# Token write moved behind the low halves of x, and W2 by halves of its inner dimension, in the expert stage of a graph and mixture-of-experts layer

## The chip, the cores and the metric

The kernel runs on one core of a Trainium2 chip. Its engines run side by side and meet at semaphores only: TensorE (PE, with its weight loads as PEld), VectorE (DVE), ScalarE (ACT), GpSimd (POOL), and SyncE (SP), which here issues transfers. The metric is the device time of one execution in microseconds (us), the median of several runs. One further execution was profiled; its rows are what this document reads.

## The reference

The layer takes 6250 nodes of 512 features and 100000 edges. A graph convolution and a linear attention over the normalised features are added to x, and then a mixture of eight experts with a top-2 router:

```python
router_logits = jnp.einsum('bsd,de->bse', x, Wg)
top_logits, top_idx = jax.lax.top_k(router_logits, TOP_K)
top_w = jax.nn.softmax(top_logits, axis=-1)
combine = jnp.sum(jax.nn.one_hot(top_idx, E, dtype=x.dtype) * top_w[..., None], axis=-2)
...
for e in range(E):
    h = jax.nn.silu(xt @ W1[e]) @ W2[e]
    out = out + cw[:, e:e + 1] * h
```

W1[e] is 512 x 256 and W2[e] is 256 x 512. The result of the experts is added to the features that went into the layer norm ahead of them.

## The kernel before

The kernel has stages one behind another: edges and attention products, the mix, the routing, and the experts, which alone the change touches. The routing has written each token's row once for each of its two experts into `sorted_rows`, sorted by expert. A row has 512 normalised features and four columns of metadata: the token's number, which of its two experts this is, and the difference of the two router logits. The stage works on pairs of 128-row tiles; an expert has several pairs, numbered g through all experts, 53 in all.

What one pair does, by engine. All products run as three products of high and low parts (`hi`, `lo`) of the operands in a rounded float32, so that ScalarE makes a high part by a copy and VectorE the low part by a subtraction.

- **SP** loads the 256 rows of a pair into `rows` (L802), a single buffer. The load of pair g + 2 waits until TensorE has transposed pair g + 1 out of it (`x_turned`) and VectorE has copied its metadata (`meta_copied`). At the start of an expert SP also loads weights of an expert further on.
- **TensorE** (`pair`, L894) does the W1 products of pair g into `ps_h`, one for each half f of the inner dimension of 256, twelve matmuls each; then `turn_rows(g + 1)`, eight transposes of the next pair into `ps_x`; then the W2 products of pair g, six matmuls of 128 x 512 for each of the two output tiles n, into `ps_y[n]`. `product` (L136) runs over the chunks of the inner dimension and waits ahead of chunk f for `s_lo_set`; a helper has all these matmuls on line L142. W2 into `ps_y[n]` waits for `y_set[n]`, the eviction of the pair before.
- **ScalarE** (`pair`, L929) computes a tanh for the weight (`squashed`), the silu of each half into `s` (L937) and its high part `s_t[0]` (L939), then the high part of the next pair's x (L920), in the first pair of an expert the high parts of the next expert's weights (L927), and last evicts `ps_y[0]` into `y`, scaled by the token's weight (L947). That last step waits for `y_ready`, `y_free` and `weight_set`.
- **VectorE** (`pair`, L993) copies the next pair's metadata (L985), writes this pair's `tokens` (L1000), makes the weight in three small instructions (L1001, L1004, L1007), the low parts of s for both halves (`s_t[1]`, L1010), those of the next x (L980), in the first pair of an expert those of the next expert's weights (L990), and evicts `ps_y[1]` (L1018).
- **GpSimd** (`use_slot`, L865) waits for `tokens_set`, then for each tile n for `y_set[n]`, and adds 128 rows of y to `out` in memory by an indirect transfer whose row numbers are `tokens` (L855). `y` and `tokens` have four slots, two for even experts and two for odd ones. After the two issues it waits until the transfers of the other slot have landed, writes numbers of unused rows into that slot's tokens by an iota (L848), and raises `y_free`: the other slot may be written again. Slots are used by twos, so an expert with an odd number of pairs makes one spare use whose rows go to unused places. At the end of an expert GpSimd waits for the last slot's transfers also.

Each engine runs its instructions in the order written, so a wait holds up all that stands behind it on the same engine.

Of the kernel before, what the change touches and what calls it, by code (L numbers as in the profile page):

```python
# [36 lines left out]
P = 128  # L37
# [91 lines left out]
def turn(pe, out, rows, ident, chunks=C):  # L129

    for c in range(chunks):
        last = pe.transpose(out[:, c * P:(c + 1) * P], rows[:, c * P:(c + 1) * P], ident)  # L132
    return last


def product(pe, out, left, right, chunks=C, ready=None, begun=None):  # L136

    for c in range(chunks):
        if ready:
            ready(c)  # L140
        for a, b in ((1, 0), (0, 1), (0, 0)):
            last = pe.matmul(out, left[a][:, c, :], right[b][:, c, :],  # L142
                             start=c == 0 and a == 1, stop=c == chunks - 1 and a + b == 0)
            if begun is not None and c == 0 and a == 1:
                last.then_inc(begun, 1)
    return last
# [593 lines left out]
def experts(nc, sb_in, ps_in, sem, turns, settle, ident, sorted_rows, bounds, pair_row, pair_mark, raw, raw_loaded,  # L740
# [7 lines left out]
    with scope:  # L748
        sb, ps = sb_in(scope), ps_in(scope)
        FC = FF // P  # L750
        w1_t, w2_t = ([[sb(f"w{m}_{b}{part}", [P, k, n], F32R) for part in ("hi", "lo")] for b in (0, 1)]
                      for m, k, n in ((1, C, FF), (2, FC, D)))
        rows = sb("rows", [P, 2, DW], F32)
        meta = sb("row_meta", [P, 4, 2, META], F32)
        tokens = sb("row_tokens", [P, SLOTS, 2], I32)
# [4 lines left out]
        s_t = [sb(f"s_t{m}", [P, FC, 2 * P], F32R) for m in ("hi", "lo")]  # L760
# [4 lines left out]
        ps_y = [ps(f"ps_y{n}", [P, 512]) for n in (0, 1)]  # L765
# [3 lines left out]
        meta_copied, tokens_set, squashed_set = sem("meta_copied"), sem("tokens_set"), sem("squashed_set")  # L769
# [4 lines left out]
        h_ready, s_set, s_hi_set, s_lo_set = (sem(n) for n in ("h_ready", "s_set", "s_hi_set", "s_lo_set"))  # L774
        y_ready, y_free = sem("y_ready"), sem("y_free")
        y_set = [sem(f"y_set{n}") for n in (0, 1)]
# [5 lines left out]
        def pairs_of_expert(eng, e):  # L782
            return (eng.value_load(bounds[0:1, bass.ds(e, 1)], min_val=0, max_val=PAIRS - 1),
                    eng.value_load(bounds[0:1, bass.ds(e + 1, 1)], min_val=2, max_val=PAIRS))
# [11 lines left out]
        with nc.Block() as block:  # L796
# [90 lines left out]
            @block.tensor  # L887
            def _(pe):
                def turn_rows(g):
                    pe.wait_ge(rows_loaded, 16 * g + 16)  # L890
                    for n in (0, 1):
                        turn(pe, ps_x[n], rows[:, n, :], ident[:, :]).then_inc(x_turned, 1)

                def pair(g, b):  # L894
                    pe.wait_ge(x_lo_set, 2 * g + 2)
                    for f in range(FC):
                        product(pe, ps_h[f][:, 0:2 * P], [w[:, :, f * P:(f + 1) * P] for w in w1_t[b]], x_t
                                ).then_inc(h_ready, 1)
                    turn_rows(g + 1)
                    for n in (0, 1):  # L900
                        pe.wait_ge(y_set[n], g + 1)
                        product(pe, ps_y[n][:, :], [part[:, :, n * P:(n + 1) * P] for part in s_t], w2_t[b], chunks=FC,
                                ready=lambda f: pe.wait_ge(s_lo_set, FC * g + f + 1)).then_inc(y_ready, 1)

                turn_rows(0)
                with pe.Fori(0, NEXP // 2) as j:
                    for b in (0, 1):
                        pe.wait_ge(weights_lo_set, 4 * j + 2 * b + 2)
                        settle(pe)
                        first, end = pairs_of_expert(pe, 2 * j + b)  # L910
                        with pe.Fori(first, end) as g:
                            pair(g, b)
                        pe.matmul(ps_mark[0:2, 0:2], ident[:, 0:2], ident[:, 0:2], start=True, stop=True
                                  ).then_inc(weights_used, 1)
# [54 lines left out]
            @block.vector  # L969
            def _(dve):  # L970
                dve.sem_inc(y_set[0], 1)
                dve.sem_inc(y_set[1], 1)
                skipped = dve.alloc_register("skipped")
                dve.reg_mov(skipped, 0)
                dve.sem_inc(weight_set, 1)

                def low_x(g, n):
                    dve.wait_ge(x_hi_set, 2 * g + n + 1)
                    these = slice(n * P, (n + 1) * P)
                    dve.tensor_tensor(x_t[1][:, :, these], ps_x[n][:, :].rearrange("p (c r) -> p c r", c=C),  # L980
                                      x_t[0][:, :, these].bitcast(F32), ALU.subtract).then_inc(x_lo_set, 1)

                def copy_meta(g, place):
                    dve.wait_ge(rows_loaded, 16 * g + 16)
                    dve.tensor_copy(meta[:, place, :, :], rows[:, :, D:DW]).then_inc(meta_copied, 1)  # L985

                def low_weights(e, b):
                    dve.wait_ge(weights_hi_set, 2 * e + 2)
                    for plain, parts in zip(raw, (w1_t, w2_t)):
                        dve.tensor_tensor(parts[b][1][:, :, :], plain[b][:, :, :], parts[b][0][:, :, :].bitcast(F32),  # L990
                                          ALU.subtract).then_inc(weights_lo_set, 1)

                def pair(g, use, b, following=None):  # L993
                    now = bass.ds(g % 4, 1)
                    copy_meta(g + 1, bass.ds((g + 1) % 4, 1))
                    dve.wait_ge(squashed_set, g + 1)
                    dve.wait_ge(y_set[0], g + 1)
                    dve.wait_ge(y_free, use + 2)
                    dve.wait_ge(meta_copied, g + 1)
                    dve.tensor_copy(tokens[:, bass.ds(use % 2 + 2 * b, 1), :], meta[:, now, :, 0]).then_inc(tokens_set, 1)  # L1000
                    dve.tensor_scalar(side[:, :], meta[:, now, :, 1].rearrange("p a n -> p (a n)"),  # L1001
                                      pair_mark[:, bass.ds(g, 1)], 0.5, ALU.is_equal, ALU.subtract).then_inc(weight_step, 1)
                    dve.wait_ge(weight_step, 2 * g + 1)
                    dve.tensor_tensor(side[:, :], side[:, :], squashed[:, bass.ds(g % 2, 1), :].rearrange("p a n -> p (a n)"),  # L1004
                                      ALU.mult).then_inc(weight_step, 1)
                    dve.wait_ge(weight_step, 2 * g + 2)
                    dve.tensor_scalar(weight[:, :], side[:, :], 0.5, None, ALU.add).then_inc(weight_set, 1)  # L1007
                    for f in range(FC):
                        dve.wait_ge(s_hi_set, FC * g + f + 1)
                        dve.tensor_tensor(s_t[1][:, f, :], s[:, f, :], s_t[0][:, f, :].bitcast(F32), ALU.subtract  # L1010
                                          ).then_inc(s_lo_set, 1)
                    for n in (0, 1):
                        low_x(g + 1, n)
                    if following is not None:
                        low_weights(*following)
                    dve.wait_ge(y_ready, 2 * g + 2)
                    dve.wait_ge(weight_set, g + 2)
                    dve.tensor_scalar(y[:, bass.ds(use % 2 + 2 * b, 1), 1, :].rearrange("p a d -> p (a d)"), ps_y[1][:, :],  # L1018
                                      weight[:, 1:2], None, ALU.mult).then_inc(y_set[1], 1)

                def expert(e, b, following):
                    first, end = pairs_of_expert(dve, e)
                    before = skipped_slots(dve, e, skipped)
                    pair(first, first + before, b, following)
                    with dve.Fori(first + 1, end) as g:
                        pair(g, g + before, b)

                low_weights(0, 0)
                low_x(0, 0)
                low_x(0, 1)  # L1030
                copy_meta(0, 0)
                dve.wait_ge(tokens_set, 2)
                with dve.Fori(0, NEXP // 2 - 1) as j:
                    for b in (0, 1):
                        expert(2 * j + b, b, (2 * j + b + 1, 1 - b))
                expert(NEXP - 2, 0, (NEXP - 1, 1))
                expert(NEXP - 1, 1, None)
# [650 lines left out]
```

## Time and profile before

| | us |
|---|---|
| median of 3 runs | 2313.8 |
| lowest to highest | 2313.48 to 2314.71 |
| the profiled execution, its own time | 2319.8 |
| its span, first to last instruction | 2318.0 |

| engine | busy us | share of the span |
|---|---|---|
| TensorE | 1842.6 | 79% |
| GpSimd | 1283.9 | 55% |
| VectorE | 1282.4 | 55% |
| ScalarE | 554.3 | 24% |

Times in a timeline are from the span's start. The share of an engine is a mean over stages that have different limits; the expert stage begins at about 1780 us. A row of the timeline ends with the idle time of its engine ahead of it and what ended that idle time. The granted clock (PEclk) is that of TensorE as a share of 2.4 GHz.

### The profile page before, as it was taken

Reading aid. Unit: us, or ns where it says so; the run is one execution under the profiler, and the core shown is the slowest. Engines: PE = TensorE matmul, PEld = TensorE weight load, DVE = VectorE, ACT = ScalarE, POOL = GpSimd, SP = SyncE. Lnnn points to the kernel's source line nnn. Section 1 sums busy time; section 2 is a strip of 40 time slices with the busy share of each in tenths; the row PEclk is TensorE's granted clock in tenths of the full one; section 3 lists DMA queues with packets and bytes.
Section 4 is the critical chain, followed back from the end, with each engine's and each line's share of the span. In section 5 each row is a group of like instructions: output and inputs, shape, how many; then the busy total and the mean of one; then the engine's idle time right before and its main releaser. Section 6 shows DMA issues by size and latency. Waiting matters only on the chain. (4 is left out here: it accounts for less than half of the span.)

```text
span 2318.0 us, 41860 instructions
## 1 busy us (share of the span) xinstructions
PE 1842.6 (79%) x9801; PEld 1340.3 (58%) x9802; DVE 1282.4 (55%) x2921; ACT 554.3 (24%) x1147; POOL 1283.9 (55%) x1252
## 2 busy tenths in 40 slices
PE   1860888999999999999997999997931667777786
PEld 1750555555555556566655777776621556666665
DVE  3888344444454555555556999997540334344433
ACT  0644111111111111111112222222620333334332
POOL 0321777777777777777772555555576233333333
PEclk9999999999999999999998999999975889999998
DMA  4406777777777777777773333333377666667665
GB/s 152 137 1 244 236 236 234 232 235 236 232 233 235 236 233 233 232 230 235 236 220 104 109 110 112 113 113 125 153 273 236 122 121 127 129 130 133 112 113 101
DMA packets 166729, 407.62 MB, mean 176 GB/s; under 512 B 22699, under 2 KB 26796, under 8 KB 166702
## 3 DMA queue, kind: packets, MB, share of 16 engines
q0 software_dynamic: 87264, 261.88, 43.6%
q1 hardware_dynamic: 66018, 119.79, 15.3%
q10 hardware_dynamic: 13420, 25.65, 3.0%
q8 instruction: 9, 0.15, 0.0%
q14 instruction: 18, 0.15, 0.0%
HBM read 300.80 MB, written 106.44 MB: 176 GB/s over the span
## 5 line engine op out<-in xcount | busy, mean ns | idle before, releaser
L1499 POOL DMA_INDIRECT gathered<-gather_table,src_now x784 | 749.9, 957 | 288.5 <-issue 275.4
L1533 PE MATMUL ps_sum<-gathered,one_hot 128*128 128x512 f16 x1952 | 460.9, 383 | 75.9 <-DMA gathered<-gather_table,src_now 36.1
L1619 DVE TENSOR_SCALAR one_hot<-iota,tile_start,dst_col 128x128 bf16 x976 | 247.0, 337 | 242.2 <-issue 242.2
L1533 PEld LDWEIGHTS ps_sum<-gathered,one_hot 128*128 x1952 | 176.2, 98 | 320.0 <-issue 138.3
L855 POOL DMA_INDIRECT out<-y,row_tokens x116 | 181.6, 1566 | 313.9 <-ACT y L947 260.6
L1607 DVE TENSOR_TENSOR acc<-acc,ps_sum x245 | 168.6, 688 | 240.6 <-PE ps_sum L1533 238.2
L142 PE MATMUL ps_qv<-w_qkv_thi,xn_tlo 128*128 128x512 f32 x392 | 174.0, 444 | 0.0
L247 POOL TENSOR_TENSOR acc<-proj_t,g 128x512 f32 (+1 forms) x49 | 63.5, 1297 | 168.9 <-DVE g L365 168.9
L142 PE MATMUL ps_qv<-w_qkv_thi,xn_thi 128*128 128x512 f32 x392 | 156.0, 398 | 0.0
L142 PE MATMUL ps_qv<-w_qkv_tlo,xn_thi 128*128 128x512 f32 x392 | 156.0, 398 | 0.0
L491 POOL DMA_INDIRECT sorted_rows<-acc,place x98 | 96.3, 983 | 49.4 <-issue 28.3
L132 PE MATMUL ps_x_e<-ident,rows 128*128 128x128 f32 x432 | 57.8, 278 | 78.1 <-DMA rows<-sorted_rows 78.1
L1018 DVE TENSOR_SCALAR y<-ps_y,weight_e 128x512 f32 x53 | 39.8, 751 | 118.3 <-PE ps_y L142 118.3
L142 PE MATMUL ps_y<-w_0hi,s_tlo 128*128 128x512 f32 x112 | 53.6, 479 | 60.2 <-DVE s_tlo L1010 60.2
L1000 DVE CAST row_tokens<-row_meta x53 | 9.0, 170 | 165.2 <-POOL row_tokens L848 154.6
L142 PE MATMUL ps_y<-w_1hi,s_tlo 128*128 128x512 f32 x100 | 49.8, 498 | 60.3 <-DVE s_tlo L1010 60.3
L132 PEld LDWEIGHTS ps_x_e<-ident,rows 128*128 128x128 f32 x432 | 49.9, 144 | 78.3 <-DMA rows<-sorted_rows 78.3
L1581 ACT ACTIVATE q<-ps_qv 128x512 f32<-128x512 f32 x49 | 29.3, 597 | 273.6 <-PE ps_qv L142 273.6
L142 PEld LDWEIGHTS ps_qv<-w_qkv_thi,xn_tlo 128*128 128x128 f32 x392 | 75.2, 192 | 29.6 <-DVE xn_tlo L1634 5.8
L142 PE MATMUL ps_k<-w_qkv_thi,xn_tlo 128*128 128x512 f32 x196 | 86.3, 441 | 0.0
L1588 ACT COPY v<-ps_qv 128x512 f32<-128x512 f32 x49 | 28.7, 586 | 239.7 <-PE ps_qv L142 239.7
L142 PEld LDWEIGHTS ps_qv<-w_qkv_thi,xn_thi 128*128 128x128 f32 x392 | 74.6, 190 | 17.5
(313 smaller groups left out, 4252.5 us busy)
## 6 DMA issues: line engine op xcount, KB each, us to landing
rows<-sorted_rows SPq DMA_DIRECT2D x55, 516.0 KB, 4.7
gathered<-gather_table,src_now POOLq DMA_INDIRECT x784, 3.8
q_rows<-q ACTq DMA_DIRECT2D x49, 256.0 KB, 3.7
proj_rows<-q_rows SPq DMA_DIRECT2D x49, 256.0 KB, 2.7
out<-acc SPq DMA_DIRECT2D x49, 256.0 KB, 2.0
x_rows_b<-in_x SPq DMA_DIRECT2D x48, 256.0 KB
proj_t<-in_x SPq DMA_DIRECT2D x48, 256.0 KB, 2.9
acc<-in_x ACTq DMA_DIRECT2D x6, 1792.0 KB, 16.7
```

The source lines that it names most:

```text
L132: last = pe.transpose(out[:, c * P:(c + 1) * P], rows[:, c * P:(c + 1) * P], ident)
L142: last = pe.matmul(out, left[a][:, c, :], right[b][:, c, :], start=c == 0 and a == 1, stop=c == chunks - 1 and a + b == 0)
L247: pool.tensor_tensor(acc[:, t, 0:D], x_rows[b][:, :], g[b % 2][:, :], ALU.add).then_inc(x2_set, 1)
L491: pool.indirect_dma_start(sorted_rows, bass.IndirectOffsetOnAxis(place[:, t, n:n + 1], 0), acc[:, t, :], None).then_inc(scattered, 16)
L855: pool.indirect_dma_start(out, bass.IndirectOffsetOnAxis(tokens[:, slot, n:n + 1], 0), y[:, slot, n, :], None, compute_op=ALU.add).then_in ...
L1018: dve.tensor_scalar(y[:, bass.ds(use % 2 + 2 * b, 1), 1, :].rearrange("p a d -> p (a d)"), ps_y[1][:, :], weight[:, 1:2], None, ALU.mult). ...
L1499: pool.indirect_dma_start(ring[:, g, e, :, :].rearrange("p a d -> p (a d)"), None, table, bass.IndirectOffsetOnAxis(src_now[b][:, g * GE + ...
L1533: last = pe.matmul(ps_sum[:, half, :], one_hot[:, half, e, :], ring[:, g, e, part, :], start=e == 0 and part == 0, stop=e == GE - 1 and pa ...
L1581: act.activation(q[:, :], ps_qv[:, :], ACT.Relu).then_inc(q_set, 1)
L1588: act.copy(v[:, :], ps_qv[:, :]).then_inc(v_set, 1)
L1607: dve.tensor_tensor(acc[:, window, 0:D], acc[:, window, 0:D], ps_sum[:, before % 2, :], ALU.add).then_inc(pair_added, 1)
L1619: last = dve.tensor_scalar(one_hot[:, half, e, :], iota[:, :], start, dst_col[:, bass.ds(at * GE + e, 1)], ALU.add, ALU.is_equal)
```

## The change

VectorE writes a pair's tokens, with the wait for `y_free` that this write needs, no longer ahead of the pair's weight but behind the low parts of the next x (and of weights), next to the eviction of y. ScalarE's own wait for `y_free` ahead of its eviction stays. TensorE's W2 products go through half f = 0 of the inner dimension for both output tiles, then through f = 1 for both, where before they went through both halves for one tile and then for the other.

```diff
--- before.py
+++ after.py
@@ -897,10 +897,16 @@
                         product(pe, ps_h[f][:, 0:2 * P], [w[:, :, f * P:(f + 1) * P] for w in w1_t[b]], x_t
                                 ).then_inc(h_ready, 1)
                     turn_rows(g + 1)
-                    for n in (0, 1):
-                        pe.wait_ge(y_set[n], g + 1)
-                        product(pe, ps_y[n][:, :], [part[:, :, n * P:(n + 1) * P] for part in s_t], w2_t[b], chunks=FC,
-                                ready=lambda f: pe.wait_ge(s_lo_set, FC * g + f + 1)).then_inc(y_ready, 1)
+                    for f in range(FC):
+                        pe.wait_ge(s_lo_set, FC * g + f + 1)
+                        for n in (0, 1):
+                            if f == 0:
+                                pe.wait_ge(y_set[n], g + 1)
+                            for k, m in ((1, 0), (0, 1), (0, 0)):
+                                last = pe.matmul(ps_y[n][:, :], s_t[k][:, f, n * P:(n + 1) * P], w2_t[b][m][:, f, :],
+                                                 start=f == 0 and k == 1, stop=f == FC - 1 and k + m == 0)
+                            if f == FC - 1:
+                                last.then_inc(y_ready, 1)
 
                 turn_rows(0)
                 with pe.Fori(0, NEXP // 2) as j:
@@ -995,9 +1001,7 @@
                     copy_meta(g + 1, bass.ds((g + 1) % 4, 1))
                     dve.wait_ge(squashed_set, g + 1)
                     dve.wait_ge(y_set[0], g + 1)
-                    dve.wait_ge(y_free, use + 2)
                     dve.wait_ge(meta_copied, g + 1)
-                    dve.tensor_copy(tokens[:, bass.ds(use % 2 + 2 * b, 1), :], meta[:, now, :, 0]).then_inc(tokens_set, 1)
                     dve.tensor_scalar(side[:, :], meta[:, now, :, 1].rearrange("p a n -> p (a n)"),
                                       pair_mark[:, bass.ds(g, 1)], 0.5, ALU.is_equal, ALU.subtract).then_inc(weight_step, 1)
                     dve.wait_ge(weight_step, 2 * g + 1)
@@ -1013,6 +1017,8 @@
                         low_x(g + 1, n)
                     if following is not None:
                         low_weights(*following)
+                    dve.wait_ge(y_free, use + 2)
+                    dve.tensor_copy(tokens[:, bass.ds(use % 2 + 2 * b, 1), :], meta[:, now, :, 0]).then_inc(tokens_set, 1)
                     dve.wait_ge(y_ready, 2 * g + 2)
                     dve.wait_ge(weight_set, g + 2)
                     dve.tensor_scalar(y[:, bass.ds(use % 2 + 2 * b, 1), 1, :].rearrange("p a d -> p (a d)"), ps_y[1][:, :],
```

## Rows read from the trace of the kernel before

**Rows 1.** Windows: length, busy PE, PEld, DVE, ACT, POOL, PEclk, DMA share, GB/s.
```profile
1805.00:2312.00 507.00, 392.13 (x2316) 339.65 (x2316) 201.66 (x542) 188.79 (x429) 177.07 (x168) 0.91 0.65 120
...
1000.00:1400.00 400.00, 365.51 (x1718) 250.67 (x1717) 276.84 (x581) 67.77 (x123) 245.62 (x235) 0.97 0.57 175
```

**Rows 2.** Waits from 1800 us on: us in total, times, longest us.
```profile
POOL out L855 <- ACT y L947: 260.6, 46, 13.5
...
DVE row_tokens L1000 <- POOL row_tokens L848: 154.6, 50, 11.3
...
PE ps_y L142 <- DVE s_tlo L1010: 120.5, 53, 12.0
```

**Rows 3.** The chain that ended last, in the last pair: start, us, what.
```profile
2305.99 1.69 PE ps_y L142 x6
...
2308.01 0.70 ACT y L947
```

**Rows 4.** Timeline of VectorE: the first pair, the third, a steady one.
```profile
1804.72 0.17 DVE L1000 CAST row_tokens<-row_meta  x1 [9.69 <-POOLq L863]
...
1820.68 0.17 DVE L985 COPY row_meta<-rows 128x8 f32 x1 [0.46 <-DMA rows<-sorted_rows]
...
1963.84 0.17 DVE L1000 CAST row_tokens<-row_meta  x1 [2.92 <-POOL row_tokens L848]
1964.02 0.23 DVE L1001 TENSOR_SCALAR side_e<-row_meta,pair_mark 128x2 f32 x1
...
1964.72 0.75 DVE L1010 TENSOR_TENSOR s_tlo<-s,s_thi 128x256 fp32r<-128x256 f32 x2
1965.39 1.28 DVE L980 TENSOR_TENSOR x_tlo<-ps_x_e,x_thi 128x512 fp32r<-128x512 f32 x2
...
1972.63 0.17 DVE L1000 CAST row_tokens<-row_meta  x1 [3.29 <-POOL row_tokens L848]
```

**Rows 5.** Timeline of TensorE: second pair's W2 product, then the steady pair.
```profile
1816.15 0.50 PE L142 MATMUL ps_y<-w_0hi,s_tlo 128*128 128x512 f32 x1 [1.56 <-DVE s_tlo L1010]
...
1965.19 0.50 PE L142 MATMUL ps_y<-w_0hi,s_tlo 128*128 128x512 f32 x1 [2.19 <-DVE s_tlo L1010]
...
1968.09 0.28 PE L142 MATMUL ps_h<-x_thi,w_0lo 128*128 128x256 f32 x1
...
1970.90 1.03 PE L132 MATMUL ps_x_e<-ident,rows 128*128 128x128 f32 x8
```

**Rows 6.** Timeline of ScalarE in the steady pair.
```profile
1967.19 0.69 ACT L947 ACTIVATE y<-ps_y,weight_e 128x512 f32 x1 [3.23 <-PE ps_y L142]
...
1971.52 0.41 ACT L939 CAST s_thi<-s 128x256 fp32r<-128x256 f32 x1
```

**Rows 7.** Timeline of GpSimd in the steady pair.
```profile
1968.68 1.56 POOL L855 DMA_INDIRECT out<-y,row_tokens  x1 [5.20 <-ACT y L947]
1970.54 1.56 POOL L855 DMA_INDIRECT out<-y,row_tokens  x1 [0.30 <-issue]
```

**Rows 8.** Timeline of SP's queue in the steady pair.
```profile
1972.98 0.38 SPq L802 DMA_DIRECT2D rows<-sorted_rows  x1
```

**Rows 9.** Landing of the row loads: all, then the one issued in 1870 to 1871 us.
```profile
DMA to landing us min/median/max: 3.5/4.7/7.7
...
rows<-sorted_rows SPq DMA_DIRECT2D x1, 516.0 KB, 5.6
```

**Rows 10.** Windows from token write to token write; columns as in rows 1.
```profile
1963.84:1972.63 8.79, 6.74 (x44) 5.96 (x44) 3.42 (x10) 3.26 (x9) 3.28 (x3) 1.00 0.64 120
...
1917.07:1926.94 9.87, 8.29 (x44) 7.11 (x44) 3.43 (x10) 2.92 (x8) 3.29 (x3) 0.83 0.61 109
1869.69:1888.72 19.03, 7.06 (x46) 5.98 (x46) 3.85 (x11) 5.99 (x12) 6.67 (x7) 0.82 0.79 168
1888.72:1899.45 10.73, 9.16 (x44) 7.77 (x44) 5.68 (x12) 2.59 (x7) 3.28 (x3) 0.69 0.40 52
```

## The prediction

> **What bounds the kernel now.** I read the windows first, to see how long the expert stage is and how full its engines are, then the list of waits of that stage, then the chain that ended last, then the timelines of one pair engine by engine, and last the DMA view.
>
> The stage takes 507 us and no engine fills it: TensorE is busy for 392 us, VectorE for 202, ScalarE for 189, GpSimd for 177 [rows 1]. So something is serial. The waits show a ring [rows 2]: GpSimd's scatter waits 260.6 us for ScalarE's eviction of y (L947), VectorE's token write (L1000) waits 154.6 us for GpSimd's iota (L848), TensorE's W2 product waits 120.5 us for s_lo (L1010). The chain goes the same way round to the last pair: W2 product, eviction, scatter [rows 3].
>
> One pair closes the ring. VectorE writes the tokens at 1963.84, because only then has GpSimd's iota given `y_free`; behind it, in VectorE's order, stand the pair's weight and s_lo (1964.72) [rows 4]; in the next pair ScalarE has s_hi whole at 1971.93, the token write comes at 1972.63 [rows 4, 6]. s_lo releases the W2 product at 1965.19, after TensorE stood idle for 2.19 us [rows 5]. The first six of twelve matmuls give y0, evicted at 1967.19 [rows 6]; GpSimd issues the two scatters at 1968.68 and 1970.54 [rows 7]; the iota follows, and the next token write comes at 1972.63 [rows 4]. The sum is 1.35 + 2.00 + 1.49 + 1.86 + 2.09 = 8.79 us, the window of the pair [rows 10].
>
> From the second pair's W2 product to the last pair's the mean is larger: (2305.99 - 1816.15) / 51 = 9.60 us [rows 3, 5]. Over 51 pairs that is 41.6 us above 8.79. One pair is 19.03 us, an odd expert whose spare use of a slot GpSimd runs by itself: 10.24 more than 8.79 [rows 10]. The other 31.4 are mostly the clock: the granted clock is 0.91 of 507 us, which is 91 us at the lower level of 1.2 GHz. The pair at 1917.07 has 0.83 of 9.87 us, 3.36 us at the lower level, and costs 1.08 more than a steady pair [rows 10]; 91 / 3.36 = 27 such stretches at 1.08 make 29 us.
>
> **The token write.** It goes from ahead of the pair's weights to behind low_x and, in an expert's first pair, behind low_weights. It costs the same 0.17 us. What leaves the ring is the 1.35 us from token to W2 product and the 2.00 us from there to the eviction. What still closes on `y_free` is ScalarE's wait at L945: `y_free` to eviction about 0.36 (an estimate: as long as the token write takes to follow the iota), to scatter 1.49, to the second 1.86, and 2.09 to the next `y_free` as VectorE saw it [rows 4, 6, 7], so about 5.4 us. Behind the moved wait stand the token write, the eviction of y1, and the next pair's copy of the meta columns; GpSimd waits for the tokens only ahead of a scatter that needs y0 anyway. I cost the move at nothing in a steady pair: low_x ends 2.2 us after s_lo begins (1965.39 + 1.28 against 1964.72) [rows 4], well before y1's product is over. If that cover is gone, `y_free` late by one microsecond costs the meta copy and so s_lo one microsecond.
>
> **What is late next.** TensorE's own work without the 2.19 us idle is 8.79 - 2.19 = 6.60 us [rows 5, 10]: 2.90 for W2, 2.81 for W1 (1968.09 to 1970.90), 1.03 for the transposes [rows 5], in all 6.74 when their first fills are counted. But `rows` is one buffer. SP can issue the load of the pair after next only when the transposes have read it: 1970.90 to 1972.98 is 2.08 us [rows 5, 8], and the load lands 3.5, 4.7 or 7.7 us after issue (least, median, most) [rows 9]. Before, this is hidden: 2.08 + 4.7 = 6.8 of 8.79. Afterwards it is longer than TensorE's work. VectorE sees it already at times: 1820.68 is a meta copy that waited 0.46 us for a load [rows 4].
>
> The landing is the unknown. I place its issue 2 us behind the second scatter: W2 begins about 1.2 us after the transposes do, y0 is ready after nine matmuls instead of six and the scatter follows as before, so the second scatter comes 7.2 us after one turn, at the next one. Before it was 2.44 behind [rows 7, 8]. I take 4.9, between the median and the 5.6 of a load beside the weights' transfer [rows 9]; the ends are 3.5 and 5.6. With 0.15 us for the handing over (an estimate: s_lo's first half at about 1965.10 releases W2 at 1965.19 [rows 4, 5]) the period is 2.08 + 4.9 + 0.15 = 7.13. A second ring is as long: landing, 0.15 and 0.17 for the meta copy, 0.70 for the pair's weight, 0.47 to W2, 2.90 and 2.81 to the next transposes, 7.2 [rows 4, 5]. I take **7.2 us** for a pair.
>
> The row shows what the load has to share: in a steady pair of 8.79 us the DMA share is 0.64, over the stage 0.65 [rows 1, 10]. The Trainium skill (DMA: Bandwidth & Descriptors, section Issuing engines are not separate DMA queues) says that transfers started by different engines all run on the same 16 DMA engines and interleave. That speaks against the change: loads and scatters come closer together. By that rule the time would be the crowded case's, 2253 us.
>
> **The product by halves.** The same twelve matmuls, each with its weight load, in another order: no instruction more. y0 is complete after nine instead of six, three matmuls of (2.90 / 12) 0.24 us later, 0.7 us; y1 as before. The eviction of y0 has that slack while the period is 7.2 and the `y_free` ring 5.4. What it buys is time for s_lo's second half, which is wanted 1.4 us behind the first instead of 0.7. ScalarE's second cast ends 1.03 us after the transposes began (1971.52 + 0.41 - 1970.90) [rows 5, 6], so s_lo's second half is ready by about 1.5, and even the old order would want it only near 1.9: I cost the order at nothing but the 0.7 us at the very end.
>
> **The beginning.** The first pair's token write waits 9.69 us for GpSimd's first scatters, until 1804.72, and the W2 products follow [rows 4]. Now only ScalarE's eviction waits there: 1804.72, then 0.7 for it, about 2.0 for the tanh and both halves' silu and cast (a cast is 0.41 [rows 6]), 0.5 for s_lo, so the second pair's W2 product begins at about 1808 instead of 1816.15 [rows 5].
>
> **The sum.** From 1808: 51 periods of 7.2 are 367. The odd expert's spare use is GpSimd's and stays: between 0 and 10.24, of which the slack takes some; 7.5. Seven changes of expert: the weights' split adds 5.68 - 3.42 = 2.26 us to VectorE ahead of the token write [rows 10], and the loads of the weights after next go ahead of a row load; between 0 and 5 each, I take 2.4, 17. Clock: falls follow pairs in which TensorE stands idle a quarter of the time; in a stage where it is busy for 366 of 400 us the clock is 0.97 [rows 1]. I leave seven falls at the changes of expert, at between 1.08 and 8.29 - 6.74 = 1.55 us each [rows 10]; 1.3, so 9. So the last W2 product begins at 1808 + 367 + 7.5 + 17 + 9 = 2208.5 instead of 2305.99, and with the 0.7 the gain is 97 us. The profiled execution's own time is 2319.8 (span 2318.0), which becomes 2223; it stands 6.0 above the median of 2313.8, so **2217 us**.
>
> **Rivals.**
> - TensorE bounds. Loads that miss the scatters land sooner (3.5 at the least), and the period falls to 6.74: 51 x 0.46 = 23 less, 2194. Against it: the meta copy's ring and the median landing.
> - The load is crowded. It lands after 5.6 as beside the weights; the period is 7.83, with the meta ring 7.9, 36 more: 2253. For it: the DMA share of 0.65 becomes 0.8. Against it: scatters have slack and needn't land in the load's stretch.
> - The clock still falls. 27 stretches at 1.55 instead of seven add 31 us: 2248.
> - The wait only moves. `y_free` is late enough that ScalarE's eviction, ahead of the next silu, sets the pair as before: about 2314. It needs a `y_free` ring of 9 us where I count 5.4.
> - Slower: the row load, now first in the ring, queues behind the scatters as it did at the stage's start, 7.7 us [rows 9]. The period is 2.08 + 7.7 + 0.15 = 9.93, 51 x 2.73 = 139 more: 2356. It decides from a landing of 6.9, where the gain of 97 / 51 = 1.9 us a pair is gone. Against it: there scatters without a pause stood ahead, in a steady pair two.
>
> **How the numbers follow.** About 0.2% is what a measurement of this kernel can tell from no change. The forecast has 0.58, with its own range of 2200 to 2236 (landing 4.6 to 5.2, the changes of expert from half to one and a half of my 17); TensorE as bound 0.14, the crowded load 0.15, the clock 0.07: all faster, 0.94 together. The wait that only moves has 0.03 (same), the queueing load 0.03 (slower). From 2190 to 2255 all but about 0.15 is held, the rest lying mostly above.
>
> **What would show it.** After the change the token write should wait little, and the waits of VectorE's meta copy or TensorE's transposes on the load should have grown to about a microsecond a pair; W2 should start within 0.5 us of the transposes' end; the scatters should be about 7.2 us apart; the granted clock of the stage should be above 0.95. I am wrong if ScalarE's eviction waits for `y_free` in most pairs, if loads land after 5.5 us, or if TensorE has no idle time before the transposes.

## The result, and the profile after

| | before | after |
|---|---|---|
| median of 4 runs, us | 2314.26 | 2216.2 |
| lowest to highest | 2313.48 to 2314.87 | 2211.5 to 2218.33 |
| the profiled execution, its own time | 2319.8 | 2214.51 |
| its span | 2318.0 | 2212.8 |

The ratio is 0.9574, with a 95% interval of 0.9556 to 0.9591: faster by 4.3%, 98 us. The forecast was 2217. That the total fell on it hides terms that were off in opposite ways, which the rows show.

The windows of the kernel after, with the columns of [rows 1]: the expert stage, and then one pair after another from W2 product to W2 product.

```profile
1805.00:2205.00 400.00, 357.68 (x2271) 310.20 (x2269) 195.45 (x526) 186.25 (x421) 175.03 (x167) 0.98 0.78 151
...
2033.45:2040.28 6.83, 6.74 (x45) 5.97 (x45) 3.49 (x11) 2.58 (x8) 2.34 (x2) 1.00 0.57 114
2040.28:2048.30 8.02, 6.96 (x45) 5.97 (x45) 3.81 (x11) 4.37 (x10) 4.22 (x5) 1.00 0.84 153
2048.30:2055.18 6.88, 6.75 (x45) 5.97 (x45) 3.42 (x11) 2.57 (x7) 2.39 (x2) 1.00 0.71 127
...
1857.03:1869.86 12.83, 6.74 (x44) 5.96 (x45) 5.73 (x13) 4.79 (x10) 4.58 (x6) 0.95 0.70 125
1869.86:1878.92 9.06, 9.06 (x44) 7.91 (x45) 3.56 (x10) 2.86 (x8) 4.95 (x6) 0.69 0.70 127
```

The stage that took 507 us now takes 400 with the same work. TensorE is busy for 89% of it instead of 77%, and its granted clock is 0.98 instead of 0.91: about 12 us at the lower level by the stretches of the trace (0.98 is rounded), against 91. A steady pair was 8.79 [rows 10]; here pairs come as a short and a long one, 6.83 and 8.02, then 6.88 and (to 2063.21) 8.03. Not the whole stage is as regular: from the second W2 product to the last, single pairs take 6.5 to 9.3 us, the odd expert's apart, and two pairs running take 15.1 us in the median, where 6.83 and 8.02 are 14.85. The last two rows are the odd expert's change: 12.83 + 9.06.

The waits of the kernel after, from 1800 us on, with the columns of [rows 2]:

```profile
DVE row_meta L991 <- DMA rows<-sorted_rows: 83.8, 47, 3.7
...
PE ps_y L906 <- DVE s_tlo L1014: 28.9, 40, 6.1
...
DVE row_tokens L1021 <- POOL row_tokens L848: 20.7, 11, 5.6
ACT y L953 <- POOL row_tokens L848: 17.8, 4, 8.0
```

The token write, which waited 154.6 us for the iota in 50 pairs, waits 20.7 us in 11, and ScalarE's eviction, which kept its wait for `y_free`, waits 17.8 us in 4. In their place stands the row load: VectorE's copy of the metadata waits for it 47 times, 83.8 us in all.

The chain that ended last, over two pairs: start, us, what.

```profile
2033.45 3.06 PE ps_y L906 x12
2036.51 2.81 PE ps_h L142 x24
2039.32 0.89 PE ps_x_e L132 x8
...
2041.34 4.97 DMA rows<-sorted_rows
...
2047.82 0.43 DVE s_tlo L1014
...
2048.30 3.07 PE ps_y L906 x12
```

And VectorE's timeline at the landing of that load:

```profile
2046.50 0.17 DVE L991 COPY row_meta<-rows 128x8 f32 x1 [2.15 <-DMA rows<-sorted_rows]
2046.91 0.46 DVE L1005 TENSOR_SCALAR side_e<-row_meta,pair_mark 128x2 f32 x1 [0.23 <-DVE row_meta L991]
```

This is why the pairs alternate. A load waits for the transposes; its landing releases the metadata copy, the pair's weight and s_lo; these release W2, and behind it in TensorE's order come W1 of the next pair and the transposes of the pair after that, for which the load after next waits. So the chain goes round once in two pairs and passes through one row load: 3.06 + 2.81 + 0.89 for TensorE, 1.13 to the load's issue, 4.97 to its landing, 1.98 from there to W2, 14.85 us, 7.43 a pair. The other pair of the two is TensorE's alone, 6.83. The 0.46 us of the weight's first instruction is not the usual case: of the 53 such instructions of this trace the median takes 0.23, and from a landing for which the copy waited to W2 the median is 1.75 us, as from 2031.70 to 2033.45.

### The profile page after: what moved, and what is told of

It reads as the page before. It is cut to its first block and busy times, and to the rows that moved or that the text cites. A ratio compares the mean times of both kernels' runs of the same rounds, so it can differ in the third digit from the quotient of the medians.

```text
span 2212.8 us, 41830 instructions
## 1 busy us (share of the span) xinstructions
PE 1811.5 (82%) x9799; PEld 1315.8 (59%) x9802; DVE 1283.4 (58%) x2921; ACT 554.9 (25%) x1147; POOL 1282.5 (58%) x1252
## 5 line engine op out<-in xcount | busy, mean ns | idle before, releaser
L1592 ACT ACTIVATE k<-ps_k 128x512 f32<-128x512 f32 x49 | 29.3, 597 | 220.1 <-PE ps_k L142 220.1
L142 PEld LDWEIGHTS ps_qv<-w_qkv_tlo,xn_thi 128*128 128x128 f32 x392 | 74.2, 189 | 15.6
L142 PE MATMUL ps_k<-w_qkv_thi,xn_thi 128*128 128x512 f32 x196 | 77.5, 395 | 0.0
```

Of the source, the lines that this page charges most:

```text
L142: last = pe.matmul(out, left[a][:, c, :], right[b][:, c, :], start=c == 0 and a == 1, stop=c == chunks - 1 and a + b == 0)
```

## The experiments

All ratios are to the kernel before, timed on the same chip in the same job, with 95% intervals. "Halves" is the new order of W2.

**The two parts alone.** `e1` has the token write moved and W2 in the old order; `e2` has the halves and the token write in its old place.

```diff
 # e1, against the kernel after (long lines shortened to ...)
-                    for f in range(FC):
-                        pe.wait_ge(s_lo_set, FC * g + f + 1)
-                        for n in (0, 1):
...
+                    for n in (0, 1):
+                        pe.wait_ge(y_set[n], g + 1)
+                        product(pe, ps_y[n][:, :], ...
 # e2, against the kernel after
+                    dve.wait_ge(y_free, use + 2)
                     dve.wait_ge(meta_copied, g + 1)
+                    dve.tensor_copy(tokens[...], meta[:, now, :, 0]).then_inc(tokens_set, 1)
...
-                    dve.wait_ge(y_free, use + 2)
-                    dve.tensor_copy(tokens[...], meta[:, now, :, 0]).then_inc(tokens_set, 1)
```

> The token write alone is moved; W2 runs as before, both halves for one output tile and then for the other. Theory (all of the gain is the move, since s_lo's second half is ready 0.75 us after the first one starts and the old order wants it 0.7 us after W2 starts, 0.47 later): 2216 us, within 5 of the changed kernel, a ratio to the kernel before of 0.955 to 0.960. Rival (without the halves the W2 product waits in its first tile for the second half of s_lo, some 0.3 us in each pair): 2230 us or more.

> The order by halves alone; the token write stays ahead of the pair's weight. Theory (in the ring of before the eviction of y0 stands behind W2, and nine matmuls instead of six come ahead of it, 0.70 us in each of 53 pairs): slower, 2314 + 37 = 2351 us, a ratio of 1.012 to 1.02. Rival (the order frees something in the ring): no slower than 2314 us.

`e1`: 2207.92 us, ratio 0.9540 (0.9526 to 0.9553). `e2`: 2365.23 us, ratio 1.0222 (1.0208 to 1.0236). So the move is the whole gain, and somewhat more than the 0.955 to 0.960 expected of it; the halves alone make the kernel slower, as the longer ring says. Two windows of `e2`, from W2 to W2:

```profile
2004.39:2013.88 9.49, 6.74 (x44) 5.97 (x44) 3.42 (x11) 3.40 (x8) 3.29 (x3) 0.99 0.57 108
2013.88:2024.86 10.98, 8.23 (x44) 7.09 (x45) 3.42 (x11) 3.40 (x8) 3.29 (x3) 0.85 0.50 97
```

9.49 is the 8.79 of [rows 10] and the 0.70 of three matmuls. The 14 us beyond the expected 2351 fit the clock: the second pair has 0.85 granted and costs 1.49 more. Between the second W2 product and the last, the trace of `e2` has 25 stretches at the lower level, that of the kernel before 21; at 1.49 and at 1.08 [rows 10] these are 37 and 23 us. The move is worth 0.9540, but the whole change 0.9574, which made the halves suspect of costing something in the new kernel too.

**One chip for both.** `e0` is the changed kernel itself, run again twice, and `e1` once more beside it.

> The changed kernel once more, beside the others on their chip. If the order by halves costs nothing, it is at 2208, where the kernel with the token write alone moved was; if the halves cost what the two traces show between them (mean period 7.77 against 7.62 us, 51 times), it is 8 us above that, 2216.

> The token write alone moved, once more, on one chip with the changed kernel: 8 to 9 us below it (ratios of 0.954 and 0.958 were measured on two chips).

> The changed kernel, on one chip with the token write alone: 8 to 9 us above it, a ratio of 0.9575 to 0.958. If the two differ by less than 3 us here, the halves cost nothing after all and two chips differed.

`e0` gave 2221.62 us, ratio 0.9580 (0.9567 to 0.9593), in the first of these jobs. In the second, on one chip, `e1` gave 2207.27, ratio 0.9544 (0.9530 to 0.9558), and `e0` 2216.46, ratio 0.9585 (0.9572 to 0.9598). The halves cost 9 us.

**Where the new chain is.** `e3` takes SP's reading of the row number out of the chain, `e4` the metadata copy out of s_lo's way.

```diff
 # e3
                     with sp.Fori(first, end) as g:
+                        row = row_of(g + 2)
                         sp.wait_ge(x_turned, 2 * g + 4)
...
-                        load(g + 2)
+                        load(row)
 # e4
-                    copy_meta(g + 1, bass.ds((g + 1) % 4, 1))
                     dve.wait_ge(squashed_set, g + 1)
...
                                           ).then_inc(s_lo_set, 1)
+                    copy_meta(g + 1, bass.ds((g + 1) % 4, 1))
                     for n in (0, 1):
                         low_x(g + 1, n)
```

> The changed kernel, and SP reads the row number of its next load ahead of the wait for the transposes, not behind it: some 0.7 us less from the transposes' end to the load's issue. Theory (the chain of the changed kernel goes through one row load in every two pairs: load, meta copy, weight and s_lo, W2, W1, transposes, SP, the next load, 14.9 us): 0.7 / 2 = 0.35 us less a pair, 18 us less, 2198 us. Rival (TensorE is the bound, the load is hidden): 2216 us, no change. Rival (each pair waits for its own load): 0.7 us less a pair until TensorE bounds at 6.74, 2180 us.

> The changed kernel, and VectorE copies the next pair's metadata behind s_lo instead of ahead of the pair's weight, so that s_lo no longer waits for the row load. Theory (the metadata's ring falls away, what remains is transposes, SP, load at 2.08 + 5.0 + 0.15 = 7.2 us against 7.45): 0.2 us less a pair, 10 us less, 2206 us; W2 starts within 0.3 us of the transposes' end in all pairs. Rival (the metadata's wait is in the shadow of TensorE's own wait for the same load): 2216 us, no change.

`e4`: 2206.66 us, ratio 0.9538 (0.9525 to 0.9551). That is 0.0036 to 0.0047 below the three ratios of the changed kernel, 8 to 11 us, as expected: the metadata's way from the load to s_lo was in the chain.

In `e4` half of the pairs take 7.15 us or less from W2 to W2, where the median of the kernel after is 7.62: what is left is the ring of transposes, SP and load, for which the expectation had 7.2.

`e3`: 2210.3 us, ratio 0.9548 (0.9529 to 0.9566), 6 to 9 us below the changed kernel instead of 18. None of its theories had it, and its interval reaches into that of the first measurement of the changed kernel (0.9556 to 0.9591), so that even this gain is barely clear of the noise. The landing of the row loads from 1806 to 2160 us (least, median and most, us after issue) tells why so little came. The kernel after:

```profile
DMA to landing us min/median/max: 3.6/5.0/6.1
```

And `e3`:

```profile
DMA to landing us min/median/max: 3.6/5.6/7.3
```

The load is issued 0.7 us earlier behind the transposes and takes 0.6 us longer. The time to landing did not move along with the issue: something holds the load's end.

**What holds it.** In `e6` and `e8` the second of the two scatters of each pair is left out, in `e8` with the early row number also.

```diff
                         if sets is not None:
                             pool.wait_ge(y_set[n], sets)
                             settle(pool)
+                            if n == 1:
+                                continue
...
-                    pool.reg_add(landed[slot], landed[slot], 32)
+                    pool.reg_add(landed[slot], landed[slot], 16)
```

> The changed kernel, and GpSimd scatters only the first of the two output tiles of each pair; the second tile's rows are left out of the output, so its time says only what the second scatter costs the rest. Theory (row loads share the DMA engines with the scatters, that is why they land after 5.0 us and not after the 3.5 to 3.8 they take when the scatters have drained): landing of about 3.9, the two-pair chain 1.1 shorter, 0.55 us less a pair, 28 us less, 2188 us. Rival (the landing is the load's own 516 KB): landing stays at 5.0 and the time within 5 us of the changed kernel.

> Half the scatter as in e6, its output lacking the second tile of each pair, and SP reads the row number early as in e3. In e3 the load was issued 0.73 us earlier after the transposes (1.45 against 2.19) and landed after 5.6 us instead of 5.0, so that little was gained. Theory (the scatter holds the load's end where it is; with half the scatter the earlier issue is worth its 0.7 / 2 a pair until TensorE's 6.6 to 6.7 bounds): 10 us or more below e6, 2178 us. Rival (the earlier issue is worth nothing for another reason, such as the load's own queue): the same time as e6.

`e6`: 2179.34 us, ratio 0.9398 (0.9384 to 0.9411), 42 us below the changed kernel on its chip where 28 were expected. `e8`: 2178.32 us, ratio 0.9393 (0.9381 to 0.9406), the same as `e6`; the 10 us expected between them did not come. The stage in `e6` (the columns of [rows 1]):

```profile
1806.00:2164.00 358.00, 346.16 (x2258) 307.06 (x2258) 196.06 (x522) 183.56 (x420) 92.57 (x113) 0.99 0.61 128
```

TensorE is busy for 346 of 358 us: it bounds already, so next to nothing was left for `e8` to gain, and the two times decide nothing about the early issue. The loads on the chain of `e6` landed mostly after 3.7 to 3.9 us, such as 3.81 for the one issued at 1816.34, about as its theory had it; those on the chain of the kernel after took 4.7 to 6.1. What `e8` does show is the landing of a load issued as early as in `e3`, with half the scatter beside it:

```profile
DMA to landing us min/median/max: 3.7/4.6/5.3
```

4.6 instead of 5.6 us, and again some 0.8 more than in `e6`, where the load is issued 0.7 us later behind the transposes. So the row loads are held by the scatters, and with half of them gone the pairs come down to nearly the 6.74 us that TensorE needs [rows 10]. Not all of the 42 us need be the landing: half the scatter also shortens the `y_free` ring, and VectorE and ScalarE wait 9 us for the iota in the stage of `e6` where they wait 34 in the kernel after. The two are not separated.

**Why the halves cost.** In `e9` the halves are off, and GpSimd's first scatter waits for both evictions.

```diff
                         if sets is not None:
+                            if n == 0:
+                                pool.wait_ge(y_set[1], sets)
+                                settle(pool)
                             pool.wait_ge(y_set[n], sets)
```

> The token write alone moved, W2 in the old order, and GpSimd waits for the eviction of both output tiles ahead of the first scatter, which comes some 0.7 us later by that, as it does under the order by halves. Theory (the halves cost through the later scatter, which meets the next row load): the time of the changed kernel, 8 us above the token write alone, and the row loads land after 5.0 us instead of 4.7. Rival (the halves cost in TensorE's own order, by the eviction of the first tile, or by alternating between two tiles): the time of the token write alone.

`e9`: 2238.76 us, ratio 0.9669 (0.9653 to 0.9686), 31 us above `e1` where 8 were expected. The direction speaks for the later scatter, the size shows that the edit did more. The landings of the row loads from 1806 to 2160 us have a median of 5.1 us in `e9`, and in `e1`, run again:

```profile
DMA to landing us min/median/max: 3.5/4.7/6.5
```

The waits for `y_free` in `e9`, from 1809 to 2190 us:

```profile
ACT y L950 <- POOL row_tokens L848: 46.6, 17, 8.3
...
DVE row_tokens L1018 <- POOL row_tokens L848: 34.5, 24, 6.0
```

The landing went from 4.7 to 5.1, and the kernel after has 5.0. But a scatter that waits for y1 also puts VectorE's eviction into the `y_free` ring, and the waits for `y_free` are 81 us, where `e1` run again has 35 (from 1809 to 2190 us). So the part of the 31 us that is the scatter's place is not separated from the part that is the ring.

`e2` against the kernel before is a cleaner comparison for the landing: the two differ by the halves alone, and in both the ring of before sets the pair. In [rows 7, 8] the second scatter is issued 2.44 us ahead of the next row load; in the first window of `e2` above it is 1.85 (2010.44 and 2012.29). The landings in `e2`, from 1820 to 2350 us, against the median of 4.7 in [rows 9]:

```profile
DMA to landing us min/median/max: 4.3/5.0/5.9
```

So the halves bring the scatter 0.6 us closer to the next load, and that load takes 0.25 us longer to land, with the token write in its old place as with it moved (4.73 in the kernel before and in `e1`, 4.98 in `e2` and in the kernel after, medians between the second W2 product and the last). Over 51 pairs 0.25 us would make 13 us, and 6 if every second pair pays it, as in the chain above (an estimate from these medians); 9 were measured. That the halves cost 9 us and lengthen the landing is shown. That the longer landing is the whole of the 9 us fits in size but is not isolated.

**A faster kernel.** `e7` is `e1` with the metadata copied behind s_lo; `e10` adds the early row number.

> The token write moved, W2 in the old order, and the metadata copied behind s_lo. Theory (the two edits are independent, the halves cost 8 us through the scatters' phase and the early metadata copy another 10): 2199 us. Rival (both free the same microseconds): 2207 us, as either alone.

> The token write moved, W2 in the old order, the metadata copied behind s_lo, the row number read early. Theory (the load's end is set by the scatters and not by its issue): no more than 4 us below the version without the early row number, ratio 0.948 to 0.950. Rival (with the metadata's ring gone the load's issue counts in every pair, 0.7 us until TensorE bounds): 20 us below it, ratio 0.941.

`e7`: 2202.2 us, ratio 0.9498 (0.9485 to 0.9511), on the chip on which the changed kernel had 0.9580: 19 us less, so the two edits add; against `e4`, which differs from it by the halves alone, it is 0.0040 or 9 us, the same cost of the halves once more. `e10`: 2188.53 us, ratio 0.9453 (0.9440 to 0.9466), 28 us below the changed kernel on its chip. Against `e7` it is 0.0045, about 10 us, between the 4 and the 20 of its two theories: the load's issue counts once the metadata is out of the chain, but not fully: the median landing, from 1806 to 2160 us, is 5.0 in `e10` and 4.7 in `e7`. `e10` is the fastest kernel here with the whole output. From 1805 to 2175 us TensorE is busy for 347 of 370 us.

## Why the prediction was right, and which of its steps were not

- **The ring and what the move takes from it: right.** Waits for `y_free` fell from 155 us to 38 between two engines, and `e1` has the gain by itself. The remaining ring through ScalarE's eviction does not bind, as 5.4 against 7.2 us said. Where it was lengthened (`e9`), the waits for it grew from 35 to 81 us. One reading was off without harm: low_x ends 1.95 us after s_lo begins (1965.39 + 1.28 - 1964.72), not 2.2.
- **What is late next: right in kind, the second ring wrong.** The row load set the pace, not TensorE. Landing 4.9 was forecast, 5.0 came. The forecast's second ring, 7.2 us, runs from a landing to the next transposes and is not closed: to come back to a landing it needs 2.08 and 4.9 more, and it takes two pairs for that, 14.2 us or 7.1 a pair by the forecast's own terms. Measured are 14.85, 7.43 a pair. Of the 0.67 us between them 0.49 are the way from landing to W2, forecast 1.49, here 1.98 (2046.32 to 2048.30), in the median 1.75: the weight's first instruction starts 0.23 us behind the copy, a step that the sum left out, and in this row it takes 0.46 instead of 0.23. So pairs take 0.23 us longer than forecast, 12 us over 51 of them, and their alternation was not foreseen.
- **A sign that failed by this.** W2 was to start within 0.5 us of the transposes' end. In the long pairs it starts later, 0.62 us at 2033.45 (transposes 2031.74 to 2032.83) and 0.85 at 2048.30 (2046.36 to 2047.45), and TensorE waits 28.9 us for s_lo in 40 pairs but only 12.5 us for the load ahead of its transposes, in 17. The metadata's way bound more than the transposes' ring that the forecast put first; in `e4`, without it, the transposes' ring is what is left.
- **The rule on the 16 DMA engines: borne out by mechanism, not by its price.** The Trainium skill (DMA: Bandwidth & Descriptors, section Issuing engines are not separate DMA queues) has transfers of all issuers interleave on the same engines. `e3` and `e8` agree: 5.6 us with the whole scatter beside the load, 4.6 with half. The crowded case's 5.6 as the usual landing, and its 2253 us, did not come in the changed kernel.
- **The product by halves: wrong.** It was costed at 0.7 us at the end. It costs 9 us here. The forecast did place the scatter behind nine matmuls when it placed the load's issue, but never asked where the scatter would stand with six, and so put nothing on the difference; it took the eviction's delay as slack because the `y_free` ring has room. The landing is 0.25 us longer for it (`e2`, `e1`).
- **The beginning: right.** `y_free` comes to 2.33 us ahead of the second pair's W2 product instead of 11.43 [rows 4, 5], 9.1 us less where 8.1 were forecast. ScalarE's first eviction in its timeline:

```profile
1801.70 0.69 ACT L953 ACTIVATE y<-ps_y,weight_e 128x512 f32 x1 [5.68 <-POOLq L863]
```

TensorE's timeline, the W2 products of the second pair and of the last:

```profile
1804.03 0.80 PE L906 MATMUL ps_y<-w_0hi,s_tlo 128*128 128x512 f32 x1 [0.61 <-DVE s_tlo L1014]
...
2200.06 0.50 PE L906 MATMUL ps_y<-w_1hi,s_tlo 128*128 128x512 f32 x1 [0.61 <-DVE s_tlo L1014]
```

- **The sum: near by errors that cancel.** From the second W2 product to the last are 396 us, forecast 400.5. 51 pairs at 7.43 are 379, forecast 367, 12 too few. What lies above is 17 us, forecast 33.5. Of that the odd expert's spare use is 12.83 + 9.06 - 2 x 7.43 = 7.0, forecast 7.5 without a fall of the clock, of which the 9.06, at 0.69 granted, holds one. So the changes of expert and the clock are about 10 where 26 were allowed. Between the two products the granted clock is at its lower level in three stretches, 13 us in all, where seven falls were allowed; that the weights' split lies in slack is inferred, not measured. The split between pairs and the rest hangs on the 7.43: by 15.1 us for two pairs, the stage's median, the pairs are 385, and 11 us lie above them instead of 17. Without the halves, which the same 7.43 contains, the kernel would have been below the forecast, as `e1` was.
- **The last step to 2217: luck.** The profiled execution was forecast at 2223 and took 2214.5, 8.5 less: 4.5 from the stage as above, 4.0 at its beginning, of which 3.1 come from stages that the change does not touch. From 2223 the forecast took 6.0, the distance of the profiled execution before from the median; the one after lies 2 below its median. The two nearly cancel, and 2217 stands beside 2216.2.

## What to carry to other kernels

When a wait is taken out of a ring, draw the next ring down to its single buffers before counting the gain: here one row buffer, filled only after the transposes, stood 1.4 us behind the old bound, and the instruction that happened to be queued behind its landing lengthened it. The landing time of a transfer depended here on its place among the other transfers, so an edit that delays a store by less than the store's own slack can still lengthen a load; ask where each store stands against the next load before and after. And a change of two parts is timed in its parts: the second one here cost about a tenth of what the first one gained.

## What the runs showed of the hardware

A load of 516 KB issued 0.7 us earlier behind the same scatters landed after 5.6 us instead of 5.0, and after 4.6 with half of the scatter: issue time and landing time are not independent. The same shows over the stages of the kernels with both scatters, as medians of the time from the second scatter's issue to the load's issue and of the load's landing: 2.4 us and 4.7 in the kernel before and in `e1`, 1.9 and 5.0 in the kernel after, 1.8 and 5.0 in `e2`, 1.3 and 5.6 in `e3`. TensorE's granted clock rose from 0.91 to 0.98 in the stage when its time without a matmul in a steady pair fell from 2.05 us (8.79 - 6.74) to between 0.1 and 1.1. In the kernel with the longest ring (`e2`, 2.75 us without a matmul in a steady pair) about every second pair had a lower granted clock, 0.85 in the one shown, which cost 1.49 us more.
